# End stage of a GNN and expert kernel: both layer norms on ScalarE, x fetched by chunks behind the self products, zeros written in the first layer's loop

**Trace summary.** How to read it: one execution, slowest core, us unless ns; L and a number is a source line. 1 busy time by engine, 2 the same in 40 slices (tenths; PEclk the granted TensorE clock), 3 DMA queues, 4 the chain that set the end, 5 groups by cost and what they waited for, 6 DMA issues and landing times.

```text
span 3692.7 us, 87343 instructions
## 1 busy us (share of the span) xinstructions
PE 3203.3 (87%) x16526; PEld 2551.1 (69%) x16527; DVE 2689.9 (73%) x9187; ACT 2675.2 (72%) x8169; POOL 1920.6 (52%) x1908
## 2 busy tenths in 40 slices
PE   3999999999999999699999999999998324699993
PEld 2788888888888887377777777777775224456662
DVE  4488888888888887868888888888888697111113
ACT  1399999999999998749999999999996223121220
POOL 1266666666666664026777777777772115211110
PEclk9999999999999999799999999999999555799997
DMA  6345555555555553035666666666662543122116
GB/s 139 89 131 137 137 137 139 137 137 137 137 137 137 138 136 87 12 102 144 151 150 152 150 151 152 150 151 151 151 151 59 114 113 97 51 85 79 63 53 150
DMA packets 307758, 450.29 MB, mean 122 GB/s; under 512 B 54740, under 2 KB 245637, under 8 KB 307690
## 3 DMA queue, kind: packets, MB, share of 16 engines
q0 software_dynamic: 94336, 247.57, 26.5%
q1 hardware_dynamic: 213354, 201.97, 22.2%
HBM read 399.16 MB, written 49.87 MB: 122 GB/s over the span
## 4 chain that ended last, share of the span: by engine, by line
PE 18%; issue 13%; DVE 12%; ACT 4%; DVEq 4%; SPq 1%; DMA 1%; POOL 1%; ACTq 1%; POOLq 0%
PE ps L1033 6%; PE ps L1023 6%; PE ps L937 4%; DVE zs L1317 3%; PE ps L903 2%; ACT ST L754 1%; DVE zs L1300 1%; DVEq L1258 1%; ACT resc L747 1%; DVE nlog L1300 1%; DVE mk L1291 1%; ACT mpos L731 1%; POOL tok_buf L644 1%; DVE HD L1384 1%; DVE HD L1503 1%
## 5 line engine op out<-in xcount | busy, mean ns | idle before, releaser
L631 POOL DMA_INDIRECT xj<-xl_table,src_step x1760 | 1726.1, 981 | 966.2 <-issue 467.6
L937 PE MATMUL ps<-XR,ST 128*128 x3520 | 955.1, 394 | 64.2 <-ACT ST L754 43.3
L903 PE MATMUL ps<-xj,Es 128*125 128x258 f32 x3520 | 916.9, 382 | 6.8 <-ACT Es L724 2.1
L1300 DVE CUSTOM_DVE_ANT_0 zs<-zs,att_relu 128x256 f32<-128x256 f32 x1760 | 783.0, 482 | 9.3 <-ACT zs L718 4.0
L937 PEld LDWEIGHTS ps<-XR,ST 128*128 128x128 f32 x3520 | 600.1, 190 | 212.2 <-issue 164.6
L903 PEld LDWEIGHTS ps<-xj,Es 128*125 128x125 f32 x3520 | 620.7, 188 | 105.7 <-DVE HD L1275 24.7
L1317 DVE TENSOR_TENSOR zs<-xj,ps 128x514 f32<-128x514 f32 x880 | 602.2, 684 | 29.4 <-PE ps L937 23.4
L1275 DVE SCALAR_TENSOR_TENSOR HD<-HD,resc,ps 125x258 f32 x880 | 423.5, 481 | 255.7 <-PE ps L903 139.2
L718 ACT ACTIVATE zs<-zs 128x512 f32<-128x512 f32 x880 | 545.6, 620 | 19.7 <-issue 8.6
L731 ACT ACTIVATE mpos<-dst_b,node_off 125x256 f32<-125x256 f32 x880 | 438.7, 499 | 94.2 <-DVEq L1249 48.1
L1291 DVE CUSTOM_DVE_ANT_0 mk<-mpos,ps,old_min 125x256 f32<-125x256 f32 x880 | 420.2, 478 | 55.0 <-issue 28.3
(11 more groups left out here) (258 smaller groups left out, 3861.1 us busy)
## 6 DMA issues: line engine op xcount, KB each, us to landing
dst_b<-dst_rows SPq DMA_DIRECT2D x880, 128.0 KB
xj<-xl_table,src_step POOLq DMA_INDIRECT x1760
XR<-in_L_ffn_w SPq DMA_DIRECT2D x16, 1024.0 KB, 7.8
ST<-ea_rows SPq DMA_DIRECT2D x880, 2.0 KB
xl_table<-XL SPq DMA_DIRECT2D x10, 1128.8 KB
tok_buf<-mpos SPq DMA_DIRECT2D x1, 7869.0 KB
XR<-tok_buf SPq DMA_DIRECT2D x8, 903.0 KB
y_tok<-mpos SPq DMA_DIRECT2D x1, 6144.0 KB
```

What stands on the lines that cost most here:

```text
L631: g.indirect_dma_start(xj[:, s, u, :], None, xl_table[l], bass.IndirectOffsetOnAxis(src_step[:, u, k:k + 1], 0)).then_inc(s_xj[s], 16)
L903: mm = t.matmul(ps[0:PB, 6, 0:WT], Es[:, s, u, :], xj[:, r, u, :], start=u == 0, stop=u == G - 1)
L937: mm = t.matmul(ps[:, 2 * s + u, 0:W], ST[:, r, u * P:(u + 1) * P], XR[:, bass.ds(blocks[j], 1), :].rearrange("p o w -> p (o w)"), start=T ...
L1300: return v.tensor_tensor_reduce(zs[:, s, u, 0:D], zs[:, s, u, 0:D], att_relu[:, :], 1.0, zs[:, s, u, D:W], ALU.mult, ALU.add, nlog[:, r, u ...
```

**Starting point.**

| what | before |
|---|---|
| median of three runs | 3693.98 us |
| the profiled execution's own time | 3694.52 us |
| its span in the trace | 3692.7 us |
| busy: TensorE, VectorE, ScalarE, GpSimd | 87%, 73%, 72%, 52% |
| mean granted TensorE clock | 0.941 |
| the second layer's last self product in `H` | about 2904.5 us |
| first chunk's slots known, all slots known | 3050, 3139 us |
| last put issued | about 3163 us |
| first activation of the experts | 3179.9 us |

**Computes.**

```python
h = layernorm(x)                                  # first layer norm, no scale, no shift
# _L0_gnn_ref(h, ...): residual = h
h1  = prelu(bn_train(gatv2(h,  ..., Wl1, Wr1, ...)), a1)    # first layer of the kernel
h2  = bn_train(gatv2(h1, ..., Wl2, Wr2, ...))               # second layer of the kernel
x   = x + prelu(residual + h2, a2)
# _L0_ffn_ref(layernorm(x)): second layer norm, then 8 experts
logits = t @ gate_w + gate_b; probs = softmax(logits); idx = argmax(probs)
pos  = running number of the token within its expert - 1; kept = pos < C   # C = 977
ybuf = relu(buf[e] @ w1[e] + b1[e]) @ w2[e] + b2[e]         # buf[idx, pos] = token
x   = x + ybuf[idx, pos] * (prb * kept)
```

**Patch.** Zeros: their source tile is a buffer of its own, filled at the program's start. 54 turns of the first layer's edge loop (`l == 0`) write 256 rows of `tok_buf` and 115 rows of `y_tok` each, the first turn the rest. x: the loads wait for the self products on TensorE, not for `H`, go by chunks into `XR`, and come behind the gate's weights. The GpSimd subtraction is gone: ScalarE makes the first norm in one activation per block (`Identity` with scale and shift columns), from `XR` to `XL`. VectorE adds it in one operation per chunk. The second norm is made by ScalarE from `H` straight into `XL`, all ten blocks of a chunk ahead of its transposes; TensorE reads them there. VectorE computes only the two columns.

```diff
@@ sync: edge loop of 440 steps
+   if l == 0 and j == UN - 1:
+       if isinstance(k, int):          # the rest, once
+           sp.wait_ge(s_zero_src, 1)
+           sp.dma_start(tok_buf[TURNS * TOKR:, :]..., zero_rows...).then_inc(s_zero, 16)
+           sp.dma_start(y_tok[TURNS * YR:N, :], zero_rows[0:Y_REST, 0:D]).then_inc(s_zero, 16)
+       else:
+           t0 = (k - j) // UN - 1
+           sp.dma_start(tok_buf[bass.ds(t0 * TOKR, TOKR), :].rearrange("(p r) d -> p r d", p=P),
+                        zero_rows[:, :].unsqueeze(1).to_broadcast([P, 2, WT])).then_inc(s_zero, 16)
+           sp.dma_start(y_tok[bass.ds(t0 * YR, YR), :], zero_rows[0:YR, 0:D]).then_inc(s_zero, 16)
@@ sync: end stage
-   sp.wait_ge(s_self_h, 2 * NB)
-   for a, b_ in PARTS:
-       sp.dma_start(XL[a:b_, :, 0:D], x_v[a:b_]).then_inc(s_x2, 16)
    sp.dma_start(gw_sb, ...); sp.dma_start(gb_sb, ...); sp.dma_start(b1_rows, ...)
-   ... zeros for all of tok_buf and y_tok
+   sp.wait_ge(s_self_mm, 2 * NB)
+   for c in range(CH):
+       for a, b_ in PARTS:
+           sp.dma_start(chunk(XR[a:b_, :, 0:D], c), chunk(x_v[a:b_], c)).then_inc(s_x[c], 16)
@@ gpsimd
-   pool.wait_ge(s_x2, 32)
-   for c in range(CH):
-       g.tensor_tensor(chunk(XRn, c), chunk(XLn, c), mean_c, ALU.subtract).then_inc(s_resid, 1)
@@ scalar
+   def first_ln(c):
+       act.wait_ge(s_x[c], 64)
+       for k in range(c * CB, (c + 1) * CB):
+           ins = a.activation(XL[0:PB, k, 0:D], XR[0:PB, k, 0:D], ACT.Identity, bias=ln_shift[0:PB, k:k + 1], scale=ln_rstd[0:PB, k:k + 1])
+       ins.then_inc(s_resid, 1)
+   def second_ln(c):
+       act.wait_ge(s_ln2, c + 1)
+       for k in range(c * CB, (c + 1) * CB):
+           a.activation(XL[0:PB, k, 0:D], H[0:PB, k, :], ACT.Identity, bias=ln2_shift[...], scale=ln2_rstd[...]).then_inc(s_xl2, 1)
+   act.wait_ge(s_self_h, 2 * NB)
+   first_ln(0); first_ln(1)
    for c in range(CH + 3):
-       if 2 <= c < CH + 2: tokens_copied((c - 2) * CB)
        if c < CH:
-           act.wait_ge(s_sum_h, (c + 1) * CB)
-           a.activation(chunk(XRn, c), chunk(Hn, c), ACT.Relu, scale=-1.0).then_inc(s_neg, 1)
-       if 2 <= c < CH + 2: tokens_copied((c - 2) * CB + SL)
+           act.wait_ge(s_sum_h, c + 1)
+           a.activation(chunk(XLn, c), chunk(Hn, c), ACT.Relu, scale=-1.0).then_inc(s_neg, 1)
        if 1 <= c <= CH: root(ln2_rstd, c - 1, CH + 2 + c)
+       if c + 2 < CH: first_ln(c + 2)
+       if 2 <= c < CH + 2:
+           second_ln(c - 2)
+           tokens_copied((c - 2) * CB)
+           tokens_copied((c - 2) * CB + SL)
        if c >= 3:
            act.wait_ge(s_shift, c - 2)
            a.activation(probs[0:PB, :], probs[0:PB, :], ACT.Exp).then_inc(s_exp, 1)
@@ vector: end stage
    for c in range(CH + 3):
-       second_ln((c - 2) * CB); scaled(c); 10 scalar_tensor_tensor(H, XR, ln_rstd); second_ln((c - 2) * CB + SL)
+       if c < CH: gnn_out(c)                        # *scale, +shift, + XL chunk
+       if 2 <= c < CH + 2: second_ln_cols(c - 2)    # reciprocal, -mean * rstd
        if 1 <= c <= CH: residual(c - 1)             # as before, with XL and XR exchanged, then statistics
        if c >= 3: route(c - 3)
```

More of the change, by code:

```diff
@@ L150, in program @@
         ln_rstd = sb("ln_rstd", [P, NB])
+        ln_shift = sb("ln_shift", [P, NB])
         col_a = sb("col_a", [P, NB])
@@ L258, in program @@
         total = carve(xjf, NX)
-        ln2_mean, ln2_rstd = carve(xjf, NB), carve(xjf, NB)
+        ln2_mean, ln2_rstd, ln2_shift = carve(xjf, NB), carve(xjf, NB), carve(xjf, NB)
         stats = carve(xjf, NB * 6).rearrange("p (b s) -> p b s", s=6)
@@ L275, in program @@
         triu = Srow[:, 0, 0, :]
-        g_rows = [ST[:, i, :] for i in range(4)] + [dst_b[:, 0, :]]
         g_T = [Es[:, i, :, :] for i in range(2)] + [v[:, 0:2 * PB].rearrange("p (c n) -> p c n", c=2)
@@ L283, in program @@
         b2B = Wlr[:, :, :].rearrange("p c w -> p (c w)")
-        zero_rows = mpos[:, 0:2, :].rearrange("p s e -> p (s e)")[:, 0:WT]
+        zero_rows = sb("zero_rows", [P, WT])
         XR_zero = Srow[0:1, :, :, :].rearrange("p s g e -> p (s g e)")[:, 0:W].unsqueeze(1).to_broadcast([1, NB, W])
@@ L364, in program @@
         s_self_w, s_self_t, s_self_h = sem("s_self_w"), sem("s_self_t"), sem("s_self_h")
-        s_x2 = sem("s_x2")
         s_resid = sem("s_resid")
+        s_ln2 = sem("s_ln2")
+        s_ln_col = sem("s_ln_col")
         s_sum_h = sem("s_sum_h")
@@ L387, in program @@
         s_y_put = sem("s_y_put")
-        s_b2 = sem("s_b2")
         s_get = [sem(f"s_get{c}") for c in range(CH)]
@@ L397, in program @@
         GATE = (7, 3)
-        ZEROED = 16 * (2 + (NX * CAP % P > 0) + (N % P > 0))
+        TURNS = STEPS // UN - 1
+        TOKR, YR = 2 * P, N // TURNS
+        TOK_REST = NX * CAP + N - TURNS * TOKR
+        Y_REST = N - TURNS * YR
+        assert 0 < TOK_REST <= 2 * P and TOK_REST % 2 == 0 and YR <= P and 0 < Y_REST <= P
+        ZEROED = 16 * (2 * TURNS + 2)
         PARTS = [(0, 112), (112, PB)]
@@ L504, in _ @@
                     sp.dma_start(ST[PB:PB + 2, s, :], ea_rows[:, bass.ds(tiles[j] * TE, TE)]).then_inc(s_row[s], 16)
+                    if l == 0 and j == UN - 1:
+                        if isinstance(k, int):
+                            sp.wait_ge(s_zero_src, 1)
+                            sp.dma_start(tok_buf[TURNS * TOKR:, :].rearrange("(p r) d -> p r d", r=2),
+                                         zero_rows[0:TOK_REST // 2, :].unsqueeze(1).to_broadcast([TOK_REST // 2, 2, WT])).then_inc(s_zero, 16)
+                            sp.dma_start(y_tok[TURNS * YR:N, :], zero_rows[0:Y_REST, 0:D]).then_inc(s_zero, 16)
[4 more added lines that the diff above has]
+                            sp.dma_start(y_tok[bass.ds(t0 * YR, YR), :], zero_rows[0:YR, 0:D]).then_inc(s_zero, 16)
                 if l == 0:
@@ L632, in _ @@
                                              bass.IndirectOffsetOnAxis(src_step[:, u, k:k + 1], 0)).then_inc(s_xj[s], 16)
-            pool.wait_ge(s_x2, 32)
-            for c in range(CH):
-                mean_c = chunk(ln_mean, c)[0:PB].unsqueeze(2).to_broadcast([PB, CB, D])
-                g.tensor_tensor(chunk(XRn, c), chunk(XLn, c), mean_c, ALU.subtract).then_inc(s_resid, 1)
             pool.wait_ge(s_zero, ZEROED)
@@ L785, in _ @@
                 a.activation(bn_var[:, :], bn_var[:, :], ACT.Sqrt, bias=eps_col[:, :], scale=1.0 / N).then_inc(s_root, 1)
+            def first_ln(c):
[6 more added lines that the diff above has]
+                for k in range(c * CB, (c + 1) * CB):
+                    a.activation(XL[0:PB, k, 0:D], H[0:PB, k, :], ACT.Identity, bias=ln2_shift[0:PB, k:k + 1], scale=ln2_rstd[0:PB, k:k + 1]).then_inc(s_xl2, 1)
             def tokens_copied(k0):
@@ L793, in tokens_copied @@
                     a.activation(g_T[j], ps[:, G_BANKS[j], 0:2 * PB].rearrange("p (c n) -> p c n", c=2), ACT.Copy).then_inc(s_g_T, 1)
-                for j in range(SL):
-                    a.activation(XL[0:PB, k0 + j, 0:D], g_rows[j][0:PB, :], ACT.Copy).then_inc(s_xl2, 1)
+            act.wait_ge(s_ln_col, 1)
+            act.wait_ge(s_self_h, 2 * NB)
+            first_ln(0)
+            first_ln(1)
             for c in range(CH + 3):
-                if 2 <= c < CH + 2:
-                    tokens_copied((c - 2) * CB)
                 if c < CH:
-                    act.wait_ge(s_sum_h, (c + 1) * CB)
-                    a.activation(chunk(XRn, c), chunk(Hn, c), ACT.Relu, scale=-1.0).then_inc(s_neg, 1)
-                if 2 <= c < CH + 2:
-                    tokens_copied((c - 2) * CB + SL)
+                    act.wait_ge(s_sum_h, c + 1)
+                    a.activation(chunk(XLn, c), chunk(Hn, c), ACT.Relu, scale=-1.0).then_inc(s_neg, 1)
                 if 1 <= c <= CH:
                     root(ln2_rstd, c - 1, CH + 2 + c)
+                if c + 2 < CH:
+                    first_ln(c + 2)
+                if 2 <= c < CH + 2:
+                    second_ln(c - 2)
+                    tokens_copied((c - 2) * CB)
+                    tokens_copied((c - 2) * CB + SL)
                 if c >= 3:
@@ L980, in _ @@
                         pe.wait_ge(s_shift, c - 1)
-                    with pe.Fori(0, CB // SL) as turn:
+                    for turn in range(CB // SL):
                         for j in range(SL):
@@ L985, in _ @@
                                 pe.wait_ge(s_g_T, turn * SL + c * CB)
-                            pe.wait_ge(s_staged, k + (NB + 1))
+                            pe.wait_ge(s_xl2, k + 1)
                             for h in range(2):
-                                mm = t.transpose(ps[:, G_BANKS[j], h * PB:(h + 1) * PB], g_rows[j][0:PB, h * P:(h + 1) * P], ident[0:PB, 0:PB])
+                                mm = t.transpose(ps[:, G_BANKS[j], h * PB:(h + 1) * PB],
+                                                 XL[0:PB, bass.ds(k, 1), h * P:(h + 1) * P].rearrange("p o d -> p (o d)"), ident[0:PB, 0:PB])
```

(36 more changed lines are left out.)

**Effect.** Run time went down by 0.92%.

The changed kernel takes 3658.57 us (median of four runs, 3656.97 to 3663.21) against 3693.76 us (median of four runs): a ratio of 0.9908, 95% interval 0.9891 to 0.9925, or 35.2 us less. The profiled execution took 3656.97 us, its span is 3655.2 us against 3692.7 us, the mean granted clock 0.939. One run further down (of the kernel with the zeros put back, 4930.02 us at a mean granted clock of 0.619) was in a slow state and is left out of its median.

A forecast was written before the change was run, and what follows sets the result against it. The prediction took VectorE's chain to bound the end stage until the last put: 29 us gained there, 3 us lost to the zeros, 3694 - 29 + 3 = 3668 us, range 3646 to 3690.

The forecast's parts named there:

- The first chunk's sum 50 us earlier: Head of the end stage: without the bias-transpose wait and GpSimd's subtraction, the first chunk's sum comes near 2921.6, not 2971.65 us.
- the early arrival of x: Head of the end stage: x arrives during the self products, so VectorE has the first chunk's sum 50 us earlier.
- 24 us of VectorE's work dropped: End stage, VectorE: per chunk two copies of five rows (about 1.8 us each) and 1.2 us of the sum go; 24 us.
- Some 45 us lost in waits of VectorE for the routing's exponential, 13 us in the first three routings and 12 us in the fourth: End stage routing: ScalarE's root, second norm, copies and table load precede the exponential, so the 1.25 us wait grows; 45 us lost.
- Last slots near 3111, puts to 3134, 29 us earlier: End of the end stage: last slots near 3111 instead of 3139 us, puts end near 3134 instead of 3163, experts unchanged.
- 3 us for the zeros in the loop: First layer's loop: 54 bursts of zeros of about 380 KB beside the row loads, issued three steps ahead, cost 3 us.

**Why the prediction was right, and where its steps were off.**

The prediction said 3668 us, between 3646 and 3690; the changed kernel took 3658.57 us against 3693.76. The main cause of the 35.2 us is the head of the end stage. Before, the bias rows `b1` lay in the SyncE queue behind the 6.4 MB of x, and VectorE idled 29.23 us for their transpose; then its first three chunk operations took 29.6 us beside GpSimd's subtraction instead of 8.5 us. After the change the first chunk's sum is done at 2919.4 instead of 2971.7 us. With the weights put back behind x (and x fetched after the self products) VectorE waited 24.43 us again, and the kernel took 3683.2 us instead of 3658.6.

Point by point:

- "The first chunk's sum 50 us earlier": measured 52.3 us, of which 2.1 us came in with the layers ahead of it and 50.2 us belong to the stage. The wait's share is shown by the run with the weights put back behind x. The rest, 29.6 - 8.5 = 21.1 us, is read from the two traces; no run separated it. Some 19.5 us of it go with GpSimd: beside its subtraction a product and an addition of 125x2560 took 6.02 and 6.96 us, and without it 2.82 and 2.83 us; ten additions of one block took 16.19 us beside it and 4.05 us, one chunk later, without it. The other 1.6 us come from adding in one operation per chunk in place of ten. The Trainium skill's page "SBUF — State Buffer", section "SBUF: two separate sides", says that VectorE's second pair of ports is shared with GpSimd as an exclusive lock, and that a VectorE operation with two SBUF inputs can be shut out while a GpSimd operation reads SBUF; the trace agrees that VectorE is slowed, with 6.02 against 2.82 us.
- The prediction gave the early arrival of x as the means. That was the wrong part to credit: with x fetched only after the last self product, still in ten loads and behind the weights, the kernel took 3660.6 us, and its end stage was no longer than the changed kernel's. The queue's order did it, together with the chunks, though the part of the chunks is an argument from the traces: with x late, the first chunk of x was in by 2912.75 us and the last of it near 2934, while VectorE added the first chunk at 2918.1. Nor would the order alone have been enough in the kernel before, for GpSimd waited there for all of x until 2941.02 us, and VectorE's first sum needs the first of its subtractions, which took 4.46 us at the least. No run had the weights first and nothing else changed.
- "24 us of VectorE's work dropped" was sized about right, but is not all that went. From the first chunk's sum to the last slots the chain grew by 15.0 us while the waits for the exponential grew by 50.9 - 7.3 = 43.6 us, so 28.6 us went. The ten halves of the second norm had taken 1.6 to 2.2 us each on VectorE's timeline, 18.5 us in all, and the sums of the four later chunks shrank by 1.6 us each, 6.4 us: together 24.9 us. What the prediction left out is that VectorE had also waited 5.9 us for ScalarE's copies between the halves, and that new short waits for TensorE (3.0 us) stand against these; smaller items make up the rest.
- "Some 45 us lost in waits of VectorE for the routing's exponential, 13 us in the first three routings and 12 us in the fourth": measured 11.80, 13.44, 13.45 and 11.83 us, against 1.25, 1.25, 1.25 and 3.25 us. Here the reading of ScalarE's order was right, and its size too. ScalarE makes the second norm of ten rows (5.0 us) and two halves of copies, with TensorE's gates between them, before it. What the prediction did not see is that TensorE's order held the same time a second time: with the exponential alone moved ahead the kernel took 3661.5 us, the wait now being 14.62 us for TensorE's product that counts the tokens of each expert, which stands behind the next chunk's transposes and gates; with that product moved too it took 3621.3 us.
- "Last slots near 3111, puts to 3134, 29 us earlier": measured 3101.5 and 3125.6 us, 37.3 us earlier. By the two traces 50.2 + 28.6 - 43.6 = 35.2 us were gained in the stage, where 50 + 24 - 45 = 29 had been put down; the largest miss in it is the 5.9 us of waits between the halves. Another 2.1 us came from the layers ahead of the stage, which nothing in the prediction foresaw. The two traced spans differ by 37.5 us, the medians by 35.2.
- "3 us for the zeros in the loop": the loop did end 3.2 us later, but not for that. With the zeros written in the end stage again it ended at 1464.1 us, against 1463.0 with them in the loop and 1459.8 before the change. The number fits by luck: the step failed in its cause.

That ScalarE makes the second norm brought nothing in this order: with the norm back on VectorE the kernel took 3654.1 us, 4.5 us less. VectorE then works during a part of what had been its wait: the wait for the exponential fell from 13.45 to 8.54 us in the third routing.

What stays open: the second layer's loop, whose code was not touched, took 5.3 us less in the changed kernel and 5 to 8 us less in all six kernels made from it (1352.9 to 1355.7 us from one copy of `DEN` to the next, 1360.5 before). The first layer's loop ended 1 to 5 us later in all of them (1461.2 to 1465.2 us against 1459.8). Both rest on one trace of the kernel before, and no run told apart what does it. They are also where the 2.1 us from the layers come from.

**What to carry to other kernels.**

Ask of every queue what stands ahead of the small load that a chain is waiting for: here 64 rows of bias behind 6.4 MB of x cost 24 to 29 us, and putting them first showed no cost. Then ask what the chain needs next: here it was x itself, and by the traces the order alone, with x in one piece, would not have paid. Where work moves from a busy engine to one that serves it, look at the place that it takes in the serving engine's order: an operation on the path (here a 0.27 us exponential) pays for all that stands before it. And when moving it ahead only moves the wait, follow the new releaser one engine further before giving up: here two orders held the same 37 us, and mending the first of them alone was worth nothing.

**What the runs showed of the hardware.**

- The indirect puts come every 1.48 us (1.18 busy, 0.30 between), whatever runs beside them late in the stage, but with the same two pauses in all eight kernels: 6.5 to 8.4 us before the 20th put and 3.5 us before the 39th, with no releaser in the trace. The first five puts of the changed kernel are busy for 2.5 to 2.9 us each. The cause was not looked for.
- TensorE ran at a granted clock of 0.50 (1.2 GHz) through the whole end stage, in which it was busy for about a third of the time (70.5 of 251 us before, 70.6 of 216 us after), and at 0.93 on the mean from the end of the puts to the end of the program, before and after the change alike.
- In the kernel before, x was in after 36.4 us (2904.6 to 2941.0), in which the SyncE queue moved 7.70 MB at 212 GB/s, some 1.3 MB of it zeros issued behind x. With the zeros gone from behind it and x in ten loads instead of two it was in after about 31 us (2903 to 2934), in which 6.44 MB moved at 208 GB/s. Whether the zeros or the shape of the loads made x later is open.
